# Wide attention layers in steps of two head pairs: matmuls grouped by array shape, values and heads taken out by ScalarE

## The chip, the core and the metric

The kernel runs on one NeuronCore of a Trainium2 chip. The metric is the device time of one execution in microseconds (us). Three runs of the kernel before took 1796.62, 1797.42 and 1799.19 us; the median, 1797.42 us, is what the change is measured against.

The engines work side by side, each through its own queue, in order, and meet only at semaphores: TensorE (PE, with its weight loads as PEld) multiplies and transposes, ScalarE (ACT) and VectorE (DVE) take results out of PSUM and do the elementwise work, GpSimd (POOL) works on SBUF, SyncE (SP) issues the transfers.

## The reference

A residual stream `x` of 8 batches x 256 tokens x 128 features (float32) goes through four layers, each an attention on a context and a feed-forward part:

```
x = x + xattn_i(layernorm(x), context);   x = x + ffn_i(layernorm(x))      i = 0..3
```

The change touches layers 1 and 3, whose attention has 16 heads of width 64. Per batch and head, with `n = layernorm(x)` and `c` the context:

```
q, k, v = n @ Wq, c @ Wk, c @ Wv          # 256 x 64 each
a = softmax(q @ k.T / 8 + mask)           # 256 x 256; layer 1 masks rows, layer 3 keys
out[:, head] = a @ v;     x = x + out @ Wout (+ bias in layer 1)
```

The other layers (attention 0 and 2 with narrow heads, the four feed-forward parts) are the same instructions before and after.

## The kernel before

Each engine runs the layers of a plan one after the other. The two wide layers ("rows" for layer 1, "keys" for layer 3) share `wide_tensor`, `wide_scalar`, `wide_vector` and `wide_pool`. Their unit is a pair of heads: a batch has 8 pairs, and `wide_parts` (L800) runs `step(part, b, t)` for t = 0 to 7, written out for the first and the last batch and as a hardware loop for the six between them. The order within each engine's step is written by hand; nothing else schedules.

What is done for one pair, with the letters used below:

- **Q** (`queries_keys`, L839 and L840): two 128x256 products with the full array give the pair's queries and keys in bank 7. ScalarE takes them to QK (L955).
- **S** (`scores`, L872): four products that use 64 rows of the array each, two at a time side by side, into two of four score banks. So two pairs can have scores in PSUM at once.
- VectorE adds the mask in place (L1049, 128x1024) and takes the negated row maxima (L1051).
- ScalarE does four exponentials (`exps`, L969, 128x256 each, sums by `accum_out`). VectorE inverts the sums (`inverses`, L1056), GpSimd multiplies (L1117, two pieces).
- **T** (`transposes`, L887): eight 128x128 transposes with the full array into banks 4 and 5. VectorE takes bank 4 (`copy_pt`, L1063), ScalarE bank 5 (L978).
- **W** (`weighted`, L909): four pairs of products that fill 64 columns of the array each, into half of bank 6. ScalarE takes the pair's heads to OT (`heads_out`, L985, 128x256).

Once per batch come **V** (`values`, L852, four products of 512 columns into bank 6, taken out by VectorE at L1031), the transposed layer norm of the next batch (`norm`, L829, bank 6, taken out at L1024) and the out product of the batch before (`out_product`, L860, 16 products into bank 5, added to x at L1038).

A float32 product stands in the profile as two passes, so that S is x8, Q is x2 and x2, W x8, V x2 and the out product x32; a transpose is one pass, T is x8.

In step t TensorE runs S(t), Q(t+2), W(t-3), T(t-2). S(t) needs the exponentials of pair t-2, since it writes over their scores. VectorE starts a step with the inverses of pair t-1, so its queue holds the mask of pair t until the exponentials of t-1 are done:

```
if behind or t >= 1:
    inverses(*back_by(b, t, 1))
maxima(b, t)
```

The functions that the change touches:

## Time and profile before

| | |
|---|---|
| median of three runs | 1797.42 us |
| the profiled execution | 1804.69 us, its span 1802.9 us |
| TensorE, weight loads | 1505.2 us (83%), 956.4 us |
| VectorE, ScalarE, GpSimd | 1081.5 us, 897.9 us, 714.2 us |
| wide layer 1 | scores from 248.0 us to the out product at 580.2 us of the span |
| wide layer 3 | the same steps, last out product from 1651.8 us |

The durations below come from the profiled execution. A row of a timeline gives start, duration from the first start to the last end, engine, line, operation, output <- input, shapes and count; `[x <-Y]` is idle time before it and what ended it. Ends of matmuls are modelled, so that the distance between two starts says more than a duration.

### The profile page before, as it was taken

The page shows a single profiled execution, that of the slowest core. Times are in us where ns is not written, and L with a number is a line of the kernel's source. Part 1 is how long each engine was busy: PE and PEld are TensorE (multiplying, and loading weights), DVE is VectorE, ACT ScalarE, POOL GpSimd, SP SyncE. Part 2 cuts the span into 40 slices and gives each one's busy share as a digit, 9 for nine tenths or more (in the row PEclk, how much of TensorE's full clock was granted, in tenths as well). Part 3 has the DMA queues.
Part 4 walks back from the last instruction along what each step waited for, and adds up shares of the span by engine and source line. Part 5 has one row for each costly group of instructions (what it writes and reads, how often), then busy time and mean ns, then how long its engine had stood idle before and what let it go on. Part 6 is the DMA issues. An engine that isn't in the chain of part 4 may idle for free.

```text
span 1802.9 us, 28544 instructions
## 1 busy us (share of the span) xinstructions
PE 1505.2 (83%) x9457; PEld 956.4 (53%) x9457; DVE 1081.5 (60%) x2348; ACT 897.9 (50%) x1947; POOL 714.2 (40%) x1039
## 2 busy tenths in 40 slices
PE   5877689999998576666676888699989999997798
PEld 2434346666665366666663444344456666665343
DVE  4444447777776577677774554334367777766443
ACT  1333346666665466565561444333356666663222
POOL 5442124444443577677773333100034444433000
PEclk9999799999999689888886999889999999998899
DMA  1006000000000000000000000000000000000000
GB/s 60 13 16 259 1 4 4 6 3 3 3 3 1 0 1 1 1 1 0 1 1 7 7 7 7 4 21 1 3 3 4 3 3 3 3 0 1 1 12 12
DMA packets 13668, 21.72 MB, mean 12 GB/s; under 512 B 3200, under 2 KB 10256, under 8 KB 13072
## 3 DMA queue, kind: packets, MB, share of 16 engines
q1 hardware_dynamic: 13584, 20.63, 3.3%
q8 instruction: 49, 0.80, 0.2%
q14 instruction: 35, 0.29, 0.1%
HBM read 19.58 MB, written 1.05 MB: 11 GB/s over the span
## 4 chain that ended last, share of the span: by engine, by line
PE 58%; DVE 20%; ACT 10%; issue 6%; POOL 5%; DVEq 0%; ACTq 0%; DMA 0%; SPq 0%; POOLq 0%
DVE sb_VP L649 5%; PE bank L1571 5%; ACT sb_both L969 5%; PE bank L909 5%; PE bank L887 5%; PE bank L872 4%; PE bank L384 3%; DVE bank L1049 3%; POOL sb_QT L733 3%; PE bank L1962 3%; PE bank L860 3%; PE bank L1782 3%; DVE sb_both L1741 3%; PE bank L839 2%; DVE sb_wneg L1051 2%
## 5 line engine op out<-in xcount | busy, mean ns | idle before, releaser
L1117 POOL TENSOR_TENSOR sb_both<-sb_both,sb_winv 128x512 f32<-128x512 f32 x256 | 261.1, 1042 | 362.7 <-DVE sb_winv L1056 362.7
L1669 POOL TENSOR_TENSOR sb_KM<-sb_OT 128x1024 f32<-128x1024 f32 x128 | 247.4, 1973 | 95.4 <-DVE sb_both L1741 91.4
L1571 PE MATMUL bank<-sb_ident,sb_both 128*128 128x128 f32 x1024 | 161.7, 324 | 106.7 <-DVE sb_both L1741 71.7
L969 ACT ACTIVATE sb_both<-bank,sb_wneg 128x256 f32<-128x256 f32 x512 | 235.6, 475 | 29.3 <-DVE sb_wneg L1051 29.0
L1741 DVE SCALAR_TENSOR_TENSOR sb_both<-sb_KM,sb_best,bank 128x1024 f32<-128x1024 f32 x128 | 159.7, 1271 | 98.8 <-ACT bank L1643 98.4
L1571 PEld LDWEIGHTS bank<-sb_ident,sb_both 128*128 128x128 f32 x1024 | 147.4, 171 | 124.4 <-DVE sb_both L1741 78.7
L649 DVE TENSOR_REDUCE sb_VP<-bank 128x8 f32<-128x2048 f32 (+1 forms) x64 | 111.1, 1757 | 100.0 <-PE bank L390 100.0
L1051 DVE TENSOR_REDUCE sb_wneg<-bank 128x4 f32<-128x1024 f32 x128 | 156.7, 1224 | 4.4
L909 PE MATMUL bank<-sb_QT,sb_VP 128*64 128x256 f32 x1024 | 138.8, 392 | 19.0 <-DVE sb_QT L1063 13.3
L1643 ACT ACTIVATE bank<-sb_KM 128x1024 f32<-128x1024 f32 x128 | 130.3, 1026 | 47.7 <-DVE sb_both L1741 31.6
L872 PE MATMUL bank<-sb_KM 64*128 64x256 f32 x1024 | 145.2, 402 | 4.9 <-ACT sb_both L969 4.9
L1199 POOL TENSOR_TENSOR sb_ntmp<-sb_rstd 128x2 f32<-128x2 f32 (+2 forms) x123 | 24.3, 197 | 304.3 <-DVE sb_rstd L209 300.1
L887 PE MATMUL bank<-sb_ident,sb_both 128*128 128x128 f32 x1024 | 139.8, 279 | 0.0
L887 PEld LDWEIGHTS bank<-sb_ident,sb_both 128*128 128x128 f32 x1024 | 110.0, 141 | 48.7 <-issue 36.2
L872 PEld LDWEIGHTS bank<-sb_KM 64*128 64x128 f32 x1024 | 88.1, 186 | 69.4 <-issue 57.6
L955 ACT ACTIVATE sb_KM<-bank 128x512 f32<-128x512 f32 x128 | 77.1, 602 | 78.9 <-PE bank L840 78.2
L978 ACT ACTIVATE sb_QT<-bank 128x512 f32<-128x512 f32 x128 | 76.5, 598 | 78.6 <-PE bank L887 78.4
L969 ACT ACTIVATION_READ_ACCUMULATOR sb_both<-bank,sb_wneg 128x1 f32 x512 | 106.3, 208 | 0.0
L909 PEld LDWEIGHTS bank<-sb_QT,sb_VP 128*64 128x64 f32 x1024 | 62.6, 136 | 80.1 <-issue 34.7
L1056 DVE RECIPROCAL sb_winv<-sb_wsum 128x4 f32<-128x4 f32 x128 | 22.7, 177 | 135.3 <-ACT sb_both L969 135.3
L384 PE MATMUL bank<-sb_QT,sb_outT 32*128 32x512 f32 x384 | 61.4, 712 | 50.8 <-POOL sb_QT L733 29.6
L1063 DVE COPY sb_QT<-bank 128x512 f32<-128x512 f32 x128 | 87.4, 683 | 25.5 <-PE bank L887 25.0
(257 smaller groups left out, 2766.2 us busy)
## 6 DMA issues: line engine op xcount, KB each, us to landing
sb_ctxT_in<-in_ctxT SPq DMA_DIRECT2D x32, 128.0 KB, 2.3
sb_F<-in_F SPq DMA_DIRECT2D x2, 1024.0 KB
sb_XO<-in_ctx SPq DMA_DIRECT2D x8, 128.0 KB, 2.1
sb_WQ<-in_WQ SPq DMA_DIRECT2D x2, 512.0 KB, 5.8
sb_WK<-in_WK SPq DMA_DIRECT2D x2, 512.0 KB, 6.8
sb_WV<-in_WV SPq DMA_DIRECT2D x2, 512.0 KB, 7.6
sb_WO<-in_WO SPq DMA_DIRECT2D x2, 512.0 KB, 8.9
sb_WKQ<-in_WKQ SPq DMA_DIRECT2D x1, 1024.0 KB, 9.5
```

What stands on the lines that cost most here:

```text
L384: pe.matmul(bank[r][:], q[rows], keys, start=True, stop=False)
L649: last = dve.tensor_reduce(to, src, AX, ALU.max, negate=True)
L872: last = pe.matmul(s[:, h, i, :], QK[rows, t, 0, i * P:(i + 1) * P], QK[rows, t, 1, :], start=True, stop=True)
L887: last = pe.transpose(bank[4 + i][:, n * P:(n + 1) * P], PRW[:, t % 4, h, i, kt * P:(kt + 1) * P], ident[:])
L909: last = pe.matmul(bank[6][rows, 0:SEQ], VW[:, kt, (2 * t + h) * 64:(2 * t + h + 1) * 64], PTW[:, t % 2, h, kt, :], start=kt == 0, stop=kt ...
L969: last = act.activation(PRW[:, t % 4, h, i, :], s[:, h, i, :], ACT.Exp, bias=wneg[:, t % 4, h, i:i + 1], accum_out=wsum[:, t % 4, h, i:i + 1])
L1051: dve.tensor_reduce(wneg[:, t % 4], s, AX, ALU.max, negate=True).then_inc(w_neg, 1)
L1117: pool.tensor_tensor(p, p, winv[:, t % 4, :, i:i + 1].broadcast_to([P, 2, SEQ]), ALU.mult).then_inc(w_norm, 1)
L1571: last = pe.matmul(weight_bank(c), gated[:, h % 4, c * P:(c + 1) * P], ident[:], is_transpose=True, start=(h == 0 and c % 4 == 0), stop=(h ...
L1643: act.activation(sig_bank(h), pairsum[:, h % 4, :], ACT.Sigmoid).then_inc(sig_ready, 1)
L1669: pool.tensor_tensor(dst, s[:, h, 0, :].unsqueeze(2).broadcast_to([P, NK, NK]), s[:, h, 1, :].unsqueeze(1).broadcast_to([P, NK, NK]), ALU. ...
L1741: dve.scalar_tensor_tensor(out=gated[:, h % 4, :], in0=pairsum[:, h % 4, :], scalar=best[:, t % 2, h, TOPK - 1:TOPK], in1=sig_bank(h), op0 ...
```

## The change

A step is now two pairs, `step(part, b, s)` with s = 0 to 3. TensorE issues both S first, then what uses the full array (norm, out product, V, T, Q, T, Q) and last both W of the two pairs before, into the two halves of bank 6. ScalarE takes the two pairs' heads in one instruction at the end of its step, and takes the values out instead of VectorE. The four exponentials of a pair are issued as two halves (`i`), between which take-outs stand. The transposed layer norm goes through bank 4, and VectorE's mask and maxima are separate calls that other work stands between.

```diff
-            def weighted(b, t):
...
+            def weighted(b, t, taken):
+                pe.wait_ge(w_v_out, A.values + taken)
+                for t in (t, t + 1):
+                    g = pair(b, t)
+                    for i in range(TPB):
+                        pe.wait_ge(w_pt[i], g + 1)
+                    if t % 2 == 0 and not known_below(g, 1):
+                        pe.wait_ge(w_ot, g)
+                    at = t % 2 * SEQ
...
-            def step(part, b, t):                          # TensorE
-                scores(b, t)
-                if t == 3 and behind:
-                    out_product(b - 1, PAIRS * b + 1)
-                if t < 6:
-                    queries_keys(b, t + 2)
...
-                    weighted(*back_by(b, t, 3))
-                    transposes(*back_by(b, t, 2))
-                    (values at t = 0, 3, 4, 7; norm at t = 5)
+            def step(part, b, s):
+                turned = back_by(b, 2 * s, 2) if behind or s >= 1 else None
+                scores(b, 2 * s)
+                scores(b, 2 * s + 1)
+                if s == 3 and more:
+                    norm(b + 1)
+                if s == 1 and behind:
+                    out_product(b - 1, PAIRS * b)
+                weighted_so_far = PAIRS * b + 2 * s - 2 if behind or s >= 2 else None
+                if s < 3:
+                    values(b, s + 1, weighted_so_far)      # waits for heads_out of the step before
+                elif more:
+                    values(b + 1, 0, weighted_so_far)
+                ahead = (b, 2 * s + 2) if s < 3 else (b + 1, 0) if more else None
+                if turned:
+                    transposes(turned[0], turned[1])
+                if ahead:
+                    queries_keys(ahead[0], ahead[1])
+                if turned:
+                    transposes(turned[0], turned[1] + 1)
+                if ahead:
+                    queries_keys(ahead[0], ahead[1] + 1)
+                if turned:
+                    weighted(turned[0], turned[1], 4 * b + min(s + 2, 5 if more else 4))
...
+            def values(b, u):                              # ScalarE, was VectorE
+                act.wait_ge(w_v, A.values + 4 * b + u + 1)
...
+                act.activation(VW[:, kt, half_ * GROUP:(half_ + 1) * GROUP], bank[6][:], ACT.Copy).then_inc(w_v_out, 1)
...
-                act.activation(OT[:, t, :], bank[6][:, 0:SEQ], ACT.Copy).then_inc(w_ot, 1)
+                act.activation(OT[:, t:t + 2, :], bank[6][:].rearrange("p (a n) -> p a n", a=2), ACT.Copy)\
+                   .then_inc(w_ot, 2)
...
+            def step(part, b, s):                          # ScalarE
+                if s == 1:
+                    exps(b, 2, 0)
+                    exps(b, 2, 1)
+                (values)
+                if turned:
+                    copy_pt(turned[0], turned[1])
+                if ahead:
+                    queries_keys(ahead[0], ahead[1])
+                exps(b, 2 * s + (s == 1), 0)
+                if turned:
+                    copy_pt(turned[0], turned[1] + 1)
+                if ahead:
+                    queries_keys(ahead[0], ahead[1] + 1)
+                exps(b, 2 * s + (s == 1), 1)
+                if s != 1:
+                    exps(b, 2 * s + 1, 0)
+                    exps(b, 2 * s + 1, 1)
+                if turned:
+                    heads_out(turned[0], turned[1])
...
+            def step(part, b, s):                          # VectorE
+                if turned:
+                    inverses(turned[0], turned[1] + 1)
+                (s == 3: take_context)
+                masked(b, 2 * s)
+                (s == 3: norm_out)
+                maxima(b, 2 * s)
+                if turned and s != 1:
+                    copy_pt(turned[0], turned[1])
+                masked(b, 2 * s + 1)
+                if turned and s != 1:
+                    copy_pt(turned[0], turned[1] + 1)
+                maxima(b, 2 * s + 1)
+                if s == 1:
+                    if behind:
+                        add_out(b - 1)
+                    inverses(b, 2)
+                    copy_pt(b, 0)
+                    copy_pt(b, 1)
+                else:
+                    (s == 0: norm_stats; s == 2: normalise)
+                    inverses(b, 2 * s)
```

Lines in brackets sum up lines of the same effect. How the order moves, for the third and second step of the last batch. On TensorE before, two steps (t = 4 and 5) stood as S, Q, W, T, V, then S, Q, W, T:

```order
L872 MATMUL bank<-sb_KM 128x256 x4
L839 MATMUL bank<-sb_xnT,sb_WQ 128x256
L840 MATMUL bank<-sb_ctxT,sb_WK 128x256
L909 MATMUL bank<-sb_QT,sb_VP 64x256 x4
L887 MATMUL bank<-sb_ident,sb_both 128x128 x8
L852 MATMUL bank<-sb_WV,sb_ctxT 128x512
L872 MATMUL bank<-sb_KM 128x256 x4
L839 MATMUL bank<-sb_xnT,sb_WQ 128x256
L840 MATMUL bank<-sb_ctxT,sb_WK 128x256
L909 MATMUL bank<-sb_QT,sb_VP 64x256 x4
```

The same two pairs on TensorE now, one step (the lines of the changed file: 873 scores, 852 values, 890 transposes, 839 and 840 queries and keys, 907 weighted):

```order
L873 MATMUL bank<-sb_KM 128x256 x8
L852 MATMUL bank<-sb_WV,sb_ctxT 128x512
L890 MATMUL bank<-sb_ident,sb_both 128x128 x8
L839 MATMUL bank<-sb_xnT,sb_WQ 128x256
L840 MATMUL bank<-sb_ctxT,sb_WK 128x256
L890 MATMUL bank<-sb_ident,sb_both 128x128 x8
L839 MATMUL bank<-sb_xnT,sb_WQ 128x256
L840 MATMUL bank<-sb_ctxT,sb_WK 128x256
L907 MATMUL bank<-sb_QT,sb_VP 64x256 x8
```

The array's shape (64 rows, full, 64 columns) changes three times in a step of two pairs, where it changed four times a pair. ScalarE in the same stretch before, two steps of one pair:

```order
L955 ACTIVATE sb_KM<-bank 128x512
L985 ACTIVATE sb_OT<-bank 128x256
L978 ACTIVATE sb_QT<-bank 128x4x128
L969 ACTIVATE sb_both,sb_wsum<-bank,sb_wneg 128x256 x4
L955 ACTIVATE sb_KM<-bank 128x512
L985 ACTIVATE sb_OT<-bank 128x256
L978 ACTIVATE sb_QT<-bank 128x4x128
L969 ACTIVATE sb_both,sb_wsum<-bank,sb_wneg 128x256 x4
```

And ScalarE now (976 values, 983 transposed weights, 954 queries and keys, 967 exponentials, 991 heads):

```order
L976 ACTIVATE sb_VP<-bank 128x512
L983 ACTIVATE sb_QT<-bank 128x4x128
L954 ACTIVATE sb_KM<-bank 128x512
L967 ACTIVATE sb_both,sb_wsum<-bank,sb_wneg 128x256 x2
L983 ACTIVATE sb_QT<-bank 128x4x128
L954 ACTIVATE sb_KM<-bank 128x512
L967 ACTIVATE sb_both,sb_wsum<-bank,sb_wneg 128x256 x6
L991 ACTIVATE sb_OT<-bank 128x512
```

Two of the eight exponentials stand between the two groups of take-outs, six behind the last of them.

## Rows read from the trace of the kernel before

**Rows 1.** Windows: stretch, its length, busy time of engines, granted clock, DMA.

```profile
73.00:93.00 20.00, 16.26 (x158) 8.57 (x154) 10.09 (x22) 8.19 (x8) 7.89 (x22) 0.91 0.05 14
117.00:179.00 62.00, 48.53 (x501) 25.14 (x499) 28.35 (x54) 26.17 (x24) 18.32 (x47) 1.00 0.51 192
366.00:407.00 41.00, 40.49 (x267) 26.53 (x266) 30.47 (x51) 27.28 (x88) 19.04 (x30) 1.00 0.01 3
```

**Rows 2.** The chain that ended last, 297 to 600 us: start, length, engine, line.

```profile
299.24 3.77 PE bank L860 x32
...
497.12 0.69 DVE sb_VP L1031
...
505.20 3.77 PE bank L860 x32
...
545.83 3.77 PE bank L860 x32
```

**Rows 3.** Timeline of TensorE, 458.5 to 476 us.

```profile
458.71 1.13 PE L872 MATMUL bank<-sb_KM 64*128 64x256 f32 x8
459.78 0.70 PE L839 MATMUL bank<-sb_xnT,sb_WQ 128*128 128x256 f32 x2
...
460.84 1.08 PE L909 MATMUL bank<-sb_QT,sb_VP 128*64 128x256 f32 x8
461.85 1.09 PE L887 MATMUL bank<-sb_ident,sb_both 128*128 128x128 f32 x8
462.88 1.13 PE L872 MATMUL bank<-sb_KM 64*128 64x256 f32 x8
463.94 3.84 PE L860 MATMUL bank<-sb_WO,sb_OT 128*128 128x128 f32 x32
467.61 0.60 PE L839 MATMUL bank<-sb_xnT,sb_WQ 128*128 128x256 f32 x2
...
469.59 1.09 PE L887 MATMUL bank<-sb_ident,sb_both 128*128 128x128 f32 x8
470.52 1.02 PE L852 MATMUL bank<-sb_WV,sb_ctxT 128*128 128x512 f32 x2
471.47 1.14 PE L872 MATMUL bank<-sb_KM 64*128 64x256 f32 x8
```

**Rows 4.** TensorE inside one scores block: timelines that begin one pass later each.

```profile
459.03 0.60 PE L872 MATMUL bank<-sb_KM 64*128 64x256 f32 x4
...
459.25 0.60 PE L872 MATMUL bank<-sb_KM 64*128 64x256 f32 x4
```

**Rows 5.** Timeline of ScalarE, 540.5 to 544.5 us.

```profile
540.70 0.60 ACT L978 ACTIVATE sb_QT<-bank 128x512 f32<-128x512 f32 x1 [0.69 <-PE bank L887]
541.20 0.47 ACT L969 ACTIVATE sb_both<-bank,sb_wneg 128x256 f32<-128x256 f32 x1
...
542.10 0.48 ACT L969 ACTIVATE sb_both<-bank,sb_wneg 128x256 f32<-128x256 f32 x1
...
542.90 0.22 ACT L969 ACTIVATION_READ_ACCUMULATOR sb_both<-bank,sb_wneg 128x1 f32 x1
```

**Rows 6.** Timeline of VectorE, 563.8 to 570.6 us.

```profile
565.20 1.21 DVE L1049 TENSOR_TENSOR bank<-bank,sb_rowpen 128x1024 f32<-128x1024 f32 x1
566.44 1.22 DVE L1051 TENSOR_REDUCE sb_wneg<-bank 128x4 f32<-128x1024 f32 x1
567.58 0.68 DVE L1063 COPY sb_QT<-bank 128x512 f32<-128x512 f32 x1
569.66 0.18 DVE L1056 RECIPROCAL sb_winv<-sb_wsum 128x4 f32<-128x4 f32 x1 [1.40 <-ACT sb_both L969]
```

**Rows 7.** Timeline of all engines at the layer's start, 242 to 262 us.

```profile
248.04 1.14 PE L872 MATMUL bank<-sb_KM 64*128 64x256 f32 x8
...
250.89 1.28 ACT L969 ACT_TABLE_LOAD   x1
...
254.48 2.04 POOL L1117 TENSOR_TENSOR sb_both<-sb_both,sb_winv 128x512 f32<-128x512 f32 x2 [12.79 <-DVE sb_winv L1056]
```

**Rows 8.** Timeline of TensorE at the layer's end, 575 to 586 us.

```profile
580.24 3.84 PE L860 MATMUL bank<-sb_WO,sb_OT 128*128 128x128 f32 x32 [0.47 <-ACT sb_OT L985]
```

More of the change, by code:

```diff
@@ L800, in wide_parts @@
         def wide_parts(eng, step):
-            for t in range(PAIRS):
-                step("first", 0, t)
+            for s in range(PAIRS // 2):
+                step("first", 0, s)
             with eng.Fori(1, BATCH - 1) as b:
-                for t in range(PAIRS):
-                    step("loop", b, t)
-            for t in range(PAIRS):
-                step("last", BATCH - 1, t)
+                for s in range(PAIRS // 2):
+                    step("loop", b, s)
+            for s in range(PAIRS // 2):
+                step("last", BATCH - 1, s)
         def back_by(b, t, n):
@@ L889, in transposes @@
                     last.then_inc(w_turned, 1)
-            def weighted(b, t):
-                g = pair(b, t)
-                for i in range(TPB):
-                    pe.wait_ge(w_pt[i], g + 1)
-                if not known_below(g, 1):
-                    pe.wait_ge(w_ot, g)
-                if t in (0, 4):
-                    pe.wait_ge(w_v_out, A.values + 4 * b + (2 if t == 0 else 4))
-                elif t in (1, 2):
-                    pe.wait_ge(w_v_out, A.values + 4 * b + t + 2)
-                elif t in (3, 5, 6) and not (isinstance(b, int) and b == BATCH - 1):
-                    if t == 3:
-                        pe.wait_ge(w_ln_out, A.batches + b + 2)
-                    else:
-                        pe.wait_ge(w_v_out, A.values + 4 * b + t)
-                for kt in range(TPB):
-                    for h in range(2):
-                        rows = slice(64 * h, 64 * h + 64)
-                        last = pe.matmul(bank[6][rows, 0:SEQ], VW[:, kt, (2 * t + h) * 64:(2 * t + h + 1) * 64],
-                                         PTW[:, t % 2, h, kt, :], start=kt == 0, stop=kt == TPB - 1)
-                last.then_inc(w_av, 1)
@@ L913, in step @@
[L913 to L934 removed]
+            def weighted(b, t, taken):
[7 more added lines that the diff above has]
+                    at = t % 2 * SEQ
+                    for kt in range(TPB):
+                        for h in range(2):
+                            rows = slice(64 * h, 64 * h + 64)
+                            last = pe.matmul(bank[6][rows, at:at + SEQ], VW[:, kt, (2 * t + h) * 64:(2 * t + h + 1) * 64],
+                                             PTW[:, t % 2, h, kt, :], start=kt == 0, stop=kt == TPB - 1)
+                    last.then_inc(w_av, 1)
@@ L1023, in norm_out @@
                     dve.wait_ge(w_qk, A.pairs + PAIRS * b)
[L1024 to L1031 removed]
+                dve.tensor_copy(xnT[:], bank[4][:, 0:SEQ]).then_inc(w_ln_out, 1)
             def add_out(b):
@@ L1111, in wide_pool, with step, pair @@
         def wide_pool(pool, A):
-            def step(part, b, t):
+            def step(part, b, s):
+                for t in (2 * s, 2 * s + 1):
+                    pair(part, b, t)
+            def pair(part, b, t):
                 g = A.pairs + PAIRS * b + t
```

111 lines of the change are left out of this document (41 added, 70 removed).

## The prediction

> **What bounds the kernel now.** I read the windows of the wide layer first, then the chain that ended last, then TensorE's timeline of one batch, then ScalarE's and VectorE's. In a window of 41 us TensorE is busy 40.49 us at a granted clock of 1.00, VectorE 30.47, ScalarE 27.28, GpSimd 19.04 [rows 1]: TensorE is the bound, and the others have over 10 us of slack a batch. The chain gives the period. The out product, once a batch, starts at 299.24 and, five batches on, at 505.20 us: 41.19 us each; the next takes 40.63 [rows 2]. The 0.56 us between these is a wait for VectorE's take-out of the values, the row of L1031 [rows 2].
>
> TensorE's timeline shows what fills a batch. From one scores block to the next: S takes 1.07 us (458.71 to 459.78), Q 1.06, W 1.01, T 1.03, together 4.17 [rows 3]. Inside a block, starts are 0.22 apart (0.216 unrounded from four passes) [rows 4], so S, Q and W are four such distances, 0.86 to 0.87 each. T and V together take 1.88 from 469.59 to 471.47 with one change of shape behind them [rows 3], so T is 0.87 and V 0.86. So 3.47 us of a pair's 4.17 is passes and 0.70 goes to four changes between 64 rows, the full array and 64 columns, 0.18 each on average.
>
> **The change part by part.**
>
> *Changes of shape.* A pair had four, a step of two pairs now has three: eight become three, 5 x 0.18 = 0.9 us saved a step, 3.6 a batch. The change from W (64 columns) straight to S (64 rows) stands in no row. Bounds: 0, if only the full array is costly to enter, and 0.36, two changes in one; I take 0.18, which both neighbours have. It moves the time little, as will be seen: in three of four steps TensorE has a wait there.
>
> TensorE's own work from the second S of a step to that of the next is then: S 0.86 twice, V 0.86, T 0.87 twice, Q 0.87 twice, W 1.73, that is 7.8, and 3 x 0.18: 8.35 us. The step with the out product adds 3.57 (463.94 to 467.61 less 0.10 of the change [rows 3]): 11.92. The step with the norm adds 0.22.
>
> *ScalarE's queue.* This is what I expect to bind three of four steps. The second S of a step overwrites the scores of the second pair before, so it waits for that pair's last exponential, and that stands behind two groups of take-outs in ScalarE's queue. I follow the loop from the end of that exponential (time 0). TensorE starts S after 0.05, S with its change 1.07, the first product behind a change 0.10 longer, V 0.86, T 0.87, first Q 0.87, its last product ends 0.16 after its distance: 3.98. Then ScalarE alone: handoff 0.04; take-out of Q and K 0.50 (the distance from a 128x512 take-out to what follows, 540.70 to 541.20 [rows 5]); two exponentials 0.90 (541.20 to 542.10); take-out of transposed weights 0.50; second Q and K 0.50 (the second Q's product ended at 5.7, before ScalarE gets there); six exponentials, which is 1.92 for four (541.20 to 543.12 [rows 5]) and 0.90: 2.82. Together 5.26. The loop is 3.98 + 5.26 = 9.25 us, against 8.35 of TensorE's own work. TensorE gets its second W done at about 7.4 of that and then waits near 0.9 before the second S.
>
> *The three values' take-outs and the heads on ScalarE.* V's copy (VectorE 0.69 [rows 2], on ScalarE 0.50 of its queue) comes at 2.2 to 2.7, the first transposed take-out 3.1 to 3.6; ScalarE would be idle until the first Q at 4.0. So this is hidden with 0.4 to spare, and the 0.56 us wait for VectorE goes. The heads' take-out, now 0.6 for two pairs, ends at about 0.5 of the next loop, and V, which waits for it, starts at 1.2: hidden by 0.6. If either cover were gone, the step would be up to 0.5 longer.
>
> *VectorE.* It starts at 0.04 with the inverses, and its distances are 1.24 for a mask, 1.14 for maxima, about 0.6 for a copy [rows 6]. Mask, maxima, copy, mask, copy, maxima end at about 6.3, with the copies waiting for nothing longer than 0.1; ScalarE asks for the second pair's maxima at 7.3. Hidden by 1.0. The layer norm's statistics and the context copy lie behind or in that slack. GpSimd needs 2.04 for a pair [rows 7] and delivers the second one 2.3 after time 0; its T is due at 4.8. Hidden.
>
> *The step with the out product* (s = 1). ScalarE issues exponentials of the first pair at its start, only two are left behind the second Q, and TensorE's 11.92 us is longer than the loop. It binds there.
>
> A batch is then 9.25 + 11.92 + 9.25 + 9.47 = 39.9 us, against 41.19: 1.3 less, far from the 3.6 + 0.56 that TensorE alone would gain.
>
> *A layer.* Six intervals between out products: before 205.96 + 40.63 = 246.6, now 6 x 39.89 = 239.3, so -7.2. Start: before, the first S is at 248.04 and the out product at 299.24, 51.2 us. Now V's copy and a Q's stand ahead of the table load of 1.28 [rows 7], and the first pair's exponentials end later: second S of step 1 at 10.15, then 10.4 (its transposes wait for VectorE's late copy), 9.25, 9.47, 9.25 and 1.07: 49.6, so -1.5. End: before 34.41 (545.83 to 580.24 [rows 2, 8]). Now 11.92 + 9.25 - 1.07, then the last pair's exponentials, GpSimd, transposes, W, heads in series, 13.5: 33.6, so -0.8. A layer gains 9.5 us, and layer 3 has the same steps: 19 us. The profiled execution took 1804.69 us (span 1802.9 and 1.8 around it), 7.3 above the median; since none of the terms hangs on that, I take them off the median: 1797.4 - 19 = 1778 us.
>
> **What the Trainium skill says to this.** The rows above have the take-outs from PSUM split between two engines, VectorE the busier one [rows 1]. The Trainium skill ("TensorEngine Tiling (Array Packing)", Performance Considerations, PSUM Bottleneck) warns that packing the array makes its products faster but not their evacuation, and wants both ScalarE and VectorE used for it. By that rule, moving values to the engine whose queue is the loop is a step the wrong way. The sum stays at 1778 by the rows, where the copy falls in an idle stretch; by the rule it would be the third rival below. The same page (Tiling Modes, Key Properties) says that a change of tiling mode drains TensorE and gives no price; the 0.18 us comes from the rows.
>
> **The rivals.**
>
> *TensorE binds everywhere.* If ScalarE's take-outs overlap more closely than in these rows, the steps are 8.35, 11.92, 8.35, 8.57: 37.2 a batch, 4.0 less than before. Six intervals 23.4 us, start and end as above: 25.7 a layer, 1746 us. For it: ScalarE is busy 27 of 41 us [rows 1], its work is not more than before. Against: the order of its queue, which I followed entry by entry, leaves no such overlap; even if all between the two Qs were free, its queue from the second Q gives 9.1.
>
> *The values' copy gets into the loop.* If V comes over 0.4 us late (it waits for the heads' take-out, with 0.6 to spare), ScalarE meets the first Q with the copy still ahead of it, and three steps a batch are up to 0.5 us longer: 1.5 x 16 batches = 24 us, 1778 + 24 = 1802, slower than before. It decides at 0.43 us a step, where three steps have eaten the 1.3. For it: three things now stand in series on one bank (heads, values, both W). Against: both margins come from measured distances.
>
> *The clock.* TensorE was busy 40.49 of 41 us at clock 1.00; now it waits 0.9 in three steps of four. Elsewhere in this trace the clock does fall: 0.91 over 20 us with TensorE busy 16.26, which is 3.6 us at 1.2 in place of 2.4 GHz; but it stayed at 1.00 over 62 us in which TensorE was busy 48.53 [rows 1]. If one such stretch came in each of 16 batches, each would lose half its work, 1.8 us: 29 us, 1807. It decides at 11 stretches. With TensorE busy about 93%, more than in those 62 us, I hold it unlikely. The Trainium skill ("TensorE: Matmul & The Clock Gate", HAM oscillation) describes such a fall when a loop leaves TensorE waiting in every round; the row with 48.53 of 62 us does not follow it.
>
> *No difference to be seen*: delays of 0.3 to 0.4 a step that I don't see eat the gain, 1794 to 1801.
>
> **How the numbers follow.** My case 0.72, within it 1766 to 1790 (0.25 us a step either way is 12 us). TensorE bound or most of the way there 0.11; the values' copy 0.08; the clock 0.04; nothing to be seen 0.05. This kernel's measurement tells changes from about 0.2% (3.6 us). So faster 0.83, same 0.06, slower 0.11. The range goes down to 1758, part of the way to 1746, and up to 1796, which leaves out 0.2.
>
> **What the changed profile would show.** Right: out products in the loop about 39.9 apart; S, S, V, T, Q, T, Q, W, W on TensorE with changes only at three places, W to S under 0.36; TensorE idle 0.8 to 1.0 ahead of the second S, released by ScalarE's exponentials, in steps 0, 2 and 3 and not in step 1; no wait for a take-out of values; clock 1.00 through both layers. Wrong: no idle time there (first rival), V or the first W released by ScalarE's copies (second), a granted clock under 1.00 between the layer's first and last out product (third). If the chain of waits in a step runs through VectorE's maxima or GpSimd, I have mis-sized a slack of 1 us or more.

## The result, and the profile after

Measured side by side, the changed kernel took 1790.31 us in the median of six runs (1783.90 to 1791.40), the kernel before 1797.80 us (1795.53 to 1799.19): a ratio of 0.9954, with a 95% interval of 0.9938 to 0.9970. It is faster, as forecast, and inside the range of 1758 to 1796, but by 7.5 us where 19 were forecast. The profiled execution took 1790.68 us (span 1788.5), against 1804.69 us (span 1802.9) before: 14 us. So two things want an explanation: 14 instead of 19 in the traces, and 7.5 instead of 14 in the times.

The page of the changed kernel, TensorE's and ScalarE's shares and two groups (busy time, mean ns of one | idle time before and what ended it):

```profile
PE 1472.7 (82%) x9445; PEld 975.6 (55%) x9457; DVE 1039.1 (58%) x2284; ACT 906.6 (51%) x1947; POOL 712.9 (40%) x1039
...
L873 PE MATMUL bank<-sb_KM 64*128 64x256 f32 x1024 | 142.2, 402 | 33.6 <-ACT sb_both L967 33.6
```

TensorE is busy 32.5 us less than before, over twice what the span lost: 33.6 us of idle time stands in front of the scores, all of it ended by ScalarE's exponentials, where that group had 4.9 us before. The window of 41 us inside layer 1 that [rows 1] show for the kernel before, and the longer stretch around it. A row gives the stretch, its length, the busy time of TensorE, its weight loads, VectorE, ScalarE and GpSimd, and the granted clock:

```profile
366.00:407.00 41.00, 39.12 (x276) 28.25 (x274) 27.88 (x46) 28.73 (x93) 19.96 (x30) 1.00 0.01 3
...
300.00:570.00 270.00, 255.08 (x1780) 183.70 (x1780) 184.01 (x296) 186.89 (x591) 127.24 (x184) 1.00 0.01 3
```

TensorE is now idle 1.9 us in 41, at a granted clock of 1.00 throughout. TensorE's timeline of one batch, to be held against [rows 3], shows where:

```profile
466.53 1.95 PE L907 MATMUL bank<-sb_QT,sb_VP 128*64 128x256 f32 x16
468.41 2.00 PE L873 MATMUL bank<-sb_KM 64*128 64x256 f32 x16
470.34 1.12 PE L852 MATMUL bank<-sb_WV,sb_ctxT 128*128 128x512 f32 x2
471.30 1.04 PE L890 MATMUL bank<-sb_ident,sb_both 128*128 128x128 f32 x8
...
474.95 1.95 PE L907 MATMUL bank<-sb_QT,sb_VP 128*64 128x256 f32 x16
476.83 1.14 PE L873 MATMUL bank<-sb_KM 64*128 64x256 f32 x8
478.59 1.13 PE L873 MATMUL bank<-sb_KM 64*128 64x256 f32 x8 [0.63 <-ACT sb_both L967]
...
488.08 1.14 PE L873 MATMUL bank<-sb_KM 64*128 64x256 f32 x8 [0.63 <-ACT sb_both L967]
...
497.40 1.14 PE L873 MATMUL bank<-sb_KM 64*128 64x256 f32 x8 [0.63 <-ACT sb_both L967]
```

At 468.41, the step behind the out product (s = 2), both S stand in one block (x16). In the other three steps (s = 3, 0 and 1) the second S waits 0.63 us for exponentials of the step before. From second S to second S it is 9.49 us (478.59 to 488.08, the step with the norm) and 9.32 us (to 497.40). ScalarE's timeline of the step in between:

```profile
480.99 0.60 ACT L976 ACTIVATE sb_VP<-bank 128x512 f32<-128x512 f32 x1 [2.04 <-PE bank L852]
481.87 0.60 ACT L983 ACTIVATE sb_QT<-bank 128x512 f32<-128x512 f32 x1 [0.27 <-PE bank L890]
482.73 0.60 ACT L954 ACTIVATE sb_KM<-bank 128x512 f32<-128x512 f32 x1 [0.27 <-PE bank L840]
483.23 0.47 ACT L967 ACTIVATE sb_both<-bank,sb_wneg 128x256 f32<-128x256 f32 x1
...
484.12 0.61 ACT L983 ACTIVATE sb_QT<-bank 128x512 f32<-128x512 f32 x1
484.60 0.62 ACT L954 ACTIVATE sb_KM<-bank 128x512 f32<-128x512 f32 x1
485.08 0.50 ACT L967 ACTIVATE sb_both<-bank,sb_wneg 128x256 f32<-128x256 f32 x1
...
487.78 0.67 ACT L991 ACTIVATE sb_OT<-bank 128x512 f32<-128x512 f32 x1
```

From 482.73 on nothing is idle: take-out, two exponentials, two take-outs, six exponentials (485.08 to 487.78, 0.45 each), and 0.30 later, at 488.08, TensorE starts the second S. ScalarE's queue is what the step lasts for, though ScalarE is busy only 28.73 of 41 us. The values' take-out (480.99) stands in a stretch in which ScalarE waits for TensorE before and behind it.

The chain of waits of the layer, to be held against [rows 2]: start, length, engine, line.

```profile
257.22 2.08 PE bank L873 x8
...
277.96 1.13 PE bank L873 x8
...
287.49 1.13 PE bank L873 x8
...
296.81 1.14 PE bank L873 x8
297.94 3.77 PE bank L860 x32
...
457.28 1.14 PE bank L873 x8
...
498.54 3.77 PE bank L860 x32
...
538.50 3.77 PE bank L860 x32
...
572.28 3.85 PE bank L860 x32
```

Out products are (498.54 - 297.94) / 5 = 40.12 us apart, the last pair of them 39.96, where it was 41.19 and 40.63. The layer as the prediction cut it:

| part of a wide layer, us | before | forecast | after | gained (forecast) |
|---|---|---|---|---|
| first S to first out product | 51.20 | 49.6 | 50.88 | 0.3 (1.5) |
| six intervals of out products | 246.6 | 239.3 | 240.6 | 6.0 (7.2) |
| to the last out product | 34.41 | 33.6 | 33.78 | 0.6 (0.8) |
| sum | 332.2 | 322.5 | 325.2 | 7.0 (9.5) |

The gains in brackets are the prediction's own; from the lengths beside them they are 1.6, 7.3 and 0.8, 9.7 in all.

Layer 3 goes the same way: from its first S to the last pass of its last out product it is 335.72 us before and 328.67 after (layer 1, measured so: 335.76 and 328.79). That is 14 us for both. The last out product of the kernel before starts at 1648.4 us; the 1651.8 us given for it is where its last weights are loaded.

What lies between the two wide layers is the same code in both kernels. Its window, from the last pass of layer 1's last out product to layer 3's first S, in three profiled executions, of the kernel before, of the changed kernel, and of the changed kernel on a later occasion:

```profile
583.80:1316.24 732.44, 547.88 (x3455) 381.43 (x3453) 417.78 (x1072) 339.88 (x392) 328.19 (x352) 0.87 0.01 4
```

```profile
575.85:1308.86 733.01, 548.87 (x3450) 383.16 (x3453) 416.59 (x1071) 340.60 (x393) 327.62 (x349) 0.87 0.01 4
```

```profile
575.69:1301.45 725.76, 541.30 (x3454) 380.57 (x3452) 416.83 (x1071) 340.44 (x393) 327.62 (x349) 0.88 0.01 4
```

The third is 7.2 us shorter than the second, with the same instructions and, within 0.3 us, the same busy time on VectorE, ScalarE and GpSimd; only TensorE is busy 7.6 us less, and its granted clock is higher. In the clock's records, TensorE is at 1.2 instead of 2.4 GHz for 191.1 us of that stretch in the first two executions and for 170.7 us in the third. This part of the program moves by as much as the measured difference, and the change doesn't touch it.

### The profile page after: what moved, and what is told of

Read it like the earlier page. It is cut to its first block, busy times and chain, and to the rows that moved or that the text cites. A ratio compares the mean times of both kernels' runs of the same rounds, so it can differ in the third digit from the quotient of the medians.

```text
span 1788.5 us, 28862 instructions
## 1 busy us (share of the span) xinstructions
PE 1472.7 (82%) x9445; PEld 975.6 (55%) x9457; DVE 1039.1 (58%) x2284; ACT 906.6 (51%) x1947; POOL 712.9 (40%) x1039
## 4 chain that ended last, share of the span: by engine, by line
PE 55%; DVE 18%; ACT 13%; issue 7%; POOL 5%; DVEq 0%; ACTq 0%; DMA 0%; SPq 0%; POOLq 0%
ACT sb_both L967 7%; DVE sb_VP L649 5%; PE bank L1600 5%; PE bank L873 5%; PE bank L384 3%; PE bank L860 3%; PE bank L852 3%; PE bank L890 3%; POOL sb_QT L733 3%; PE bank L1811 3%; PE bank L1991 3%; DVE sb_both L1770 3%; PE bank L390 2%; PE bank L1819 2%; DVE bank L1063 2%
## 5 line engine op out<-in xcount | busy, mean ns | idle before, releaser
L1600 PE MATMUL bank<-sb_ident,sb_both 128*128 128x128 f32 x1024 | 161.7, 324 | 106.9 <-DVE sb_both L1770 71.7
L1600 PEld LDWEIGHTS bank<-sb_ident,sb_both 128*128 128x128 f32 x1024 | 147.3, 171 | 124.9 <-DVE sb_both L1770 79.0
L873 PE MATMUL bank<-sb_KM 64*128 64x256 f32 x1024 | 142.2, 402 | 33.6 <-ACT sb_both L967 33.6
L890 PEld LDWEIGHTS bank<-sb_ident,sb_both 128*128 128x128 f32 x1024 | 120.2, 143 | 49.5 <-issue 22.6
L890 PE MATMUL bank<-sb_ident,sb_both 128*128 128x128 f32 x1024 | 135.8, 276 | 6.5 <-POOL sb_both L1146 4.2
L907 PE MATMUL bank<-sb_QT,sb_VP 128*64 128x256 f32 x1024 | 124.8, 386 | 0.0
L967 ACT ACTIVATION_READ_ACCUMULATOR sb_both<-bank,sb_wneg 128x1 f32 x512 | 119.0, 232 | 0.0
L976 ACT ACTIVATE sb_VP<-bank 128x512 f32<-128x512 f32 x64 | 38.3, 599 | 116.8 <-PE bank L852 116.8
L907 PEld LDWEIGHTS bank<-sb_QT,sb_VP 128*64 128x64 f32 x1024 | 67.8, 136 | 48.5 <-issue 21.1
```

The source lines that it names most:

```text
L873: last = pe.matmul(s[:, h, i, :], QK[rows, t, 0, i * P:(i + 1) * P], QK[rows, t, 1, :], start=True, stop=True)
L890: last = pe.transpose(bank[4 + i][:, n * P:(n + 1) * P], PRW[:, t % 4, h, i, kt * P:(kt + 1) * P], ident[:])
L907: last = pe.matmul(bank[6][rows, at:at + SEQ], VW[:, kt, (2 * t + h) * 64:(2 * t + h + 1) * 64], PTW[:, t % 2, h, kt, :], start=kt == 0, s ...
L967: last = act.activation(PRW[:, t % 4, h, i, :], s[:, h, i, :], ACT.Exp, bias=wneg[:, t % 4, h, i:i + 1], accum_out=wsum[:, t % 4, h, i:i + 1])
L1600: last = pe.matmul(weight_bank(c), gated[:, h % 4, c * P:(c + 1) * P], ident[:], is_transpose=True, start=(h == 0 and c % 4 == 0), stop=(h ...
```

## The experiments

Two questions are tested: what makes the step last as long as it does (theory: the order of ScalarE's queue; rivals: TensorE's own work, the values' take-out), and where the missing gain went (theory: executions differ in a stretch that both kernels share; rival: the change itself costs something outside the loop).

**Both kernels again.** The kernel before against itself, and the changed kernel three more times, each on an occasion of its own.

> The kernel before, unchanged, against itself. In the profiled executions the change saved 14.3 us of span (1802.9 to 1788.5), of which 14.0 lie in the two wide layers; the medians of the timed runs differ by 7.5 only. Theory A (the profiled execution of before was a slow one, outside the wide layers, by about 7 us): this profile and the timed runs show the wide layers at 41.19 us a batch again, and spans that scatter by several us with the granted clock or the waits of the feed-forward layers; a second profile can come out anywhere from 1794 to 1805. Rival B (the profiler itself costs the kernel before 7 us, and the one after nothing): the profiled execution is again near 1804 and the timed ones near 1797.

> The changed kernel, unchanged, timed again beside the kernel before on one chip. Theory A: 1783 to 1792, a ratio of 0.993 to 0.997, the spread of single runs (1783.9 to 1791.4 so far) as large as the gain, and 40.12 us a batch in the profile whatever the time. Rival B: the timed runs stay near 1790 within 1 us.

> The changed kernel, unchanged, on the chip of these runs, for a comparison with the three beside it and a third ratio to the kernel before: 0.9917 to 0.997 by the two so far (1790.3 against 1797.8, 1789.1 against 1803.0). Both profiles have 328.7 us from the first scores to the last out product of each wide layer, against 335.8 before, so 14 us in all; what differs between executions should lie in the stretches whose code did not change, 728 to 733 us between the wide layers.

> The changed kernel again, for a ratio on this chip and for the scatter: 328.7 us from first scores to last out product in each wide layer, and between the wide layers 725 to 733 us, by 0.35 us for each us that the granted clock is at half there (191.1 and 733.0, 177.5 and 728.4, 170.7 and 725.8 so far). The ratio to the kernel before comes out between 0.990 and 0.996.

The kernel before against itself: 1800.44 us, 0.9991 (0.9981 to 1.0001); its profiled execution took 1802.69 us, 2.3 above that median and not 7, so the rival by which profiling slows this kernel by 7 us doesn't hold. The changed kernel:

| occasion | changed | before, beside it | ratio (95%) | middle stretch in its trace |
|---|---|---|---|---|
| first | 1790.31 | 1797.80 | 0.9954 (0.9938 to 0.9970) | 733.0 |
| second | 1789.07 | 1803.03 | 0.9929 (0.9917 to 0.9941) | 732.2 |
| third | 1782.94 | 1799.60 | 0.9921 (0.9895 to 0.9947) | 725.8 |
| fourth | 1789.92 | 1800.50 | 0.9942 (0.9922 to 0.9962) | 732.9 |

The differences are 7.5, 14.0, 16.7 and 10.6 us, 12.2 in the mean; the second ratio is just outside the expected 0.993 to 0.997. In all four traces the wide layers take 328.5 to 328.9 us each; what moves is the middle, and the stretch ahead of layer 1 (245.7 to 249.2 us), which the change doesn't touch either. Two traces of the kernel before have 732.4 and 728.4 us in the middle (191.1 and 177.5 us at the lower clock), and 248.0 and 249.4 ahead of layer 1. So the 7.5 us was the smallest of four readings of one gain. Why an execution spends more or less time at the lower clock there isn't shown by any run.

**One wide layer alone.** Both kernels cut off behind layer 1's attention (what is left is attention 0, its feed-forward part and wide layer 1).

```diff
-    build(nc, w, out, len(LAYERS))
+    build(nc, w, out, 3)
```

> The kernel before cut after its third part (narrow attention, first feed-forward, wide layer 1; the other five are left out and x is written then). No feed-forward layer with a toggling clock comes behind the wide layer. Theory A: the time scatters by under 1 us, and the pair of this and the next kernel shows the wide layer's gain by itself. It should be about 600 us.

> The changed kernel cut in the same way (five parts left out). Theory A: 7.0 us less than the cut kernel before (0.3 at the start, 6.0 in six batch periods, 0.6 at the end, as in the two profiles), which for two layers would be 14 us; what is missing from it in the full kernel's timed medians is then lost outside the wide layers. Rival C (the timed runs see less of the gain in the wide layers than the profiled ones): 3.5 to 4 us less.

Measured: 591.28 us (588.59 to 591.76) and 582.58 us (582.05 to 584.88), 8.7 us apart, spans 590.0 and 580.6. The rival, half the gain or less per layer, is out by the medians and by the traces, though four executions of each leave the difference uncertain by some 2 us. It is over the 7.0 expected. Out products are 41.20 and 40.09 us apart, so the loop gives what it gave in the whole kernel. 1.4 us of the rest is at the layer's end, where the last interval of the kernel before is 35.8 us here and 34.4 there, with 3.4 us at 1.2 GHz in it that the whole kernel didn't have. Another 1.0 us is at the start: the changed kernel's 6.8 us at the lower clock lie 2.4 us earlier here, and from the second S of step 1 to that of step 3 it takes 19.8 us, not 20.7.

**The values back on VectorE**, all else as changed.

```diff
-                if s < 3:
-                    values(b, s + 1)                       # ScalarE
...
+                maxima(b, 2 * s)                           # VectorE
+                if s != 1 and (s < 3 or more):
+                    values(*((b, s + 1) if s < 3 else (b + 1, 0)))
...
+                    inverses(b, 2)
+                    values(b, 2)
```

> The changed kernel, but the values are taken out by VectorE again (V's copy behind the first pair's maxima, in step 1 behind the inverses). My account (V's copy falls into an idle stretch of ScalarE, and the loop runs from the second S over V, T and the first Q to ScalarE's queue): ScalarE's loop is untouched, but on VectorE the copy of 0.6 now stands ahead of the first transposed copy and the second mask, whose slack is 1.0 us; batch period 40.1 to 40.4 us against 40.12, time within 5 us of the changed kernel. Rival (moving the values is what costs, as the second rival of the prediction had it): the period falls by 0.5 us for each of three steps, to 38.6.

Measured: 1798.83 us, 0.9994 (0.9979 to 1.0009), wide layers 334.0 and 333.9 us, out products 40.84 apart. TensorE's timeline, and VectorE's:

```profile
487.27 1.06 PE L890 MATMUL bank<-sb_ident,sb_both 128*128 128x128 f32 x8 [0.36 <-DVE sb_QT L1076]
...
492.70 1.14 PE L873 MATMUL bank<-sb_KM 64*128 64x256 f32 x8 [0.55 <-ACT sb_both L967]
```

```profile
485.85 0.67 DVE L1041 COPY sb_VP<-bank 128x512 f32<-128x512 f32 x1
486.45 0.67 DVE L1076 COPY sb_QT<-bank 128x512 f32<-128x512 f32 x1
487.05 1.22 DVE L1059 TENSOR_TENSOR bank<-bank,sb_rowpen 128x1024 f32<-128x1024 f32 x1
```

The values' copy on VectorE pushes the copy of transposed weights back, and with it the bank that the second T writes: 0.36 us on TensorE in this step and about 0.2 in the two others that wait, which ends in ScalarE's loop. So the take-out by ScalarE is worth 0.72 us a batch, 5 us a layer; the regrouping without it gives 0.35 us a batch. The expected 40.1 to 40.4 was too low, since this wait was not counted, and the time, expected within 5 us of the changed kernel, is 15.9 above that kernel's 1782.94 of the same occasion. In the traces the two wide layers are 10.7 us longer, and the stretch between them, which both kernels share, 5.5 us (731.3 against 725.8).

**Exponentials issued earlier.** In steps 0, 2 and 3 two exponentials now stand ahead of the first group of take-outs, two between the groups, and four, not six, behind the last.

```diff
+                early = behind and s != 1
+                if early:
+                    exps(b, 2 * s, 0)
                 if turned:
                     copy_pt(turned[0], turned[1])
                 if ahead:
                     queries_keys(ahead[0], ahead[1])
-                exps(b, 2 * s + (s == 1), 0)
+                exps(b, 2 * s + (s == 1), 1 if early else 0)
...
-                exps(b, 2 * s + (s == 1), 1)
+                if not early:
+                    exps(b, 2 * s + (s == 1), 1)
```

> The changed kernel with one thing moved: in steps 0, 2 and 3 ScalarE issues the first pair's two halves of exponentials one place earlier each (the first ahead of the first transposed take-out, the second between the first and the second group), so that four, not six, stand behind the second Q's take-out. My account (ScalarE's queue binds three of four steps, TensorE waits 0.63 there): the idle 0.3 + 0.3 us of ScalarE ahead of the first take-outs is filled and the loop falls from 9.3 to 8.5 us, under TensorE's own 8.7; the waits before the second S go and a batch takes 38.1 to 38.5 us in place of 40.12, 13 to 16 us a layer less, 1790 - 30 = 1760 us. Rival (the loop is bound by TensorE and VectorE's chain of mask, copy, mask, copy, maxima): the period stays within 0.3 of 40.1.

Measured: 1762.36 us, 0.9814 (0.9788 to 0.9840); 38.57 us between out products. TensorE's timeline:

```profile
468.93 2.00 PE L873 MATMUL bank<-sb_KM 64*128 64x256 f32 x16
...
474.58 0.63 PE L890 MATMUL bank<-sb_ident,sb_both 128*128 128x128 f32 x4 [0.25 <-ACT sb_QT L983]
...
477.91 2.00 PE L873 MATMUL bank<-sb_KM 64*128 64x256 f32 x16
```

The wait ahead of the second S is gone (S is x16), and a smaller one stands ahead of the second half of T, for the take-out that now comes later. Same instructions on every engine, only their order in ScalarE's queue differs: 1.55 us a batch, more than the whole change brought (1.07), and 20.6 us less than the changed kernel of the same occasion. This shows that the queue's order bound the step. The rival, a loop bound by TensorE and VectorE's chain (within 0.3 of 40.1), is out. 38.57 is just above the expected 38.1 to 38.5.

**The two W apart**, one behind each group, with everything else as changed: TensorE has five changes of shape in a step instead of three.

```diff
                 if ahead:
                     queries_keys(ahead[0], ahead[1])
+                if turned:
+                    weighted(turned[0], turned[1], taken, (0,))
                 if turned:
                     transposes(turned[0], turned[1] + 1)
                 if ahead:
                     queries_keys(ahead[0], ahead[1] + 1)
                 if turned:
-                    weighted(turned[0], turned[1], taken)
+                    weighted(turned[0], turned[1], taken, (1,))
```

> The changed kernel with the grouping of the two W undone: the first pair's W stands between the first Q and the second T, so that a step has five changes of shape in place of three, and its 0.86 us of W comes ahead of the second Q. My account (TensorE has 0.63 us of idle time in three of four steps, a change costs 0.18): the first pair's W waits for both its transposed copies, which come 0.1 to 0.2 late; ScalarE reaches the second Q 0.5 to 1.2 us later than now, since W's 0.86 and two changes of 0.36 stand ahead of it; the period grows by 0.5 to 1.0 in each of three steps and 0.4 to 0.7 in step 1, 42 to 43.5 us a batch, slower than before by 10 to 35 us. Rival (grouping by shape is what the change is worth, and place does not matter): only the two changes count, 0.36 in step 1 and nothing elsewhere, 40.5 us.

Measured: 1837.70 us, 1.0209 (1.0191 to 1.0226); 43.68 us between out products. TensorE's timeline:

```profile
493.01 1.08 PE L907 MATMUL bank<-sb_QT,sb_VP 128*64 128x256 f32 x8
494.02 1.09 PE L890 MATMUL bank<-sb_ident,sb_both 128*128 128x128 f32 x8
494.95 0.60 PE L839 MATMUL bank<-sb_xnT,sb_WQ 128*128 128x256 f32 x2
...
497.58 1.14 PE L873 MATMUL bank<-sb_KM 64*128 64x256 f32 x8 [0.58 <-ACT sb_both L970]
...
499.48 1.13 PE L873 MATMUL bank<-sb_KM 64*128 64x256 f32 x8 [0.76 <-ACT sb_both L970]
```

The W between the groups delays the second Q by its 1.0 us, ScalarE's six exponentials stand behind that Q's take-out, and both S of the next step come late. A batch grew by 3.56 us, 0.89 a step in the mean, just above the expected 42 to 43.5. The rival by which only the two changes of shape would count (40.5) is out. That the second Q's place sets the loop fits these rows; this edit also moves a W and adds two changes, and doesn't part them.

**The exponentials' table early.** One exponential of a single column at the layer's start, so that the table is loaded before the scores are there.

```diff
             act.wait_ge(stage_done, A.stages)
+            act.activation(warm[:, A.number:A.number + 1], ident[:, 0:1], ACT.Exp)
             queries_keys(0, 0)
```

The start of layer 1 in the changed kernel, all engines, for comparison with [rows 7]:

```profile
247.06 2.00 PE L873 MATMUL bank<-sb_KM 64*128 64x256 f32 x16
...
251.63 1.28 ACT L967 ACT_TABLE_LOAD   x1
...
255.40 1.13 PE L873 MATMUL bank<-sb_KM 64*128 64x256 f32 x8 [2.60 <-ACT sb_both L967]
...
257.22 2.08 PE L873 MATMUL bank<-sb_KM 64*128 64x256 f32 x8 [0.69 <-ACT sb_both L967]
...
264.06 1.04 PE L890 MATMUL bank<-sb_ident,sb_both 128*128 128x128 f32 x8
```

The window behind that wait, in the changed kernel and in the kernel before:

```profile
256.80:263.60 6.80, 6.38 (x20) 4.30 (x21) 5.62 (x7) 3.34 (x12) 5.69 (x13) 0.50 0.00 1
```

```profile
256.80:263.60 6.80, 4.31 (x31) 2.71 (x29) 3.44 (x6) 5.15 (x19) 3.38 (x10) 1.00 0.00 1
```

TensorE waits 2.60 us for the first exponentials, and from 256.8 us on, 1.4 us after that wait ends, it runs 6.8 us at 1.2 GHz: 20 passes in 6.38 busy us. Before, the longest wait there was 1.50 us and the clock stayed at 1.00.

> The changed kernel and one exponential of a column, whose result nobody reads, at the start of each wide layer on ScalarE, so that the activation table (1.28 us) is loaded while ScalarE waits for the first product. The changed kernel's start gained 0.3 us a layer in place of the 1.5 that I had forecast: TensorE waits 2.60 us for the first exponentials, and then the granted clock is at half for 6.8 us (256.8 to 263.6), which the kernel before did not have there. My account: the load costs 1.3 us and the fall of the clock 3.2 us a layer, so 1.3 us a layer less if the clock falls all the same, up to 4.5 if it does not; 3 to 9 us in all against the changed kernel. Rival (the start is bound by VectorE's masks and maxima, the clock has nothing to do with the wait): under 0.5 us a layer and the half-clock stretch stays.

Measured: 1781.95 us, 0.9890 (0.9864 to 0.9917); the wide layers take 326.4 us each, 2.0 to 2.5 less than in the four traces of the changed kernel. TensorE at the layer's start:

```profile
254.88 1.13 PE L874 MATMUL bank<-sb_KM 64*128 64x256 f32 x8 [1.60 <-ACT sb_both L968]
```

The wait is 1.00 us shorter, and the time at 1.2 GHz is 3.4 us instead of 6.8. From the first S to the first out product it is 48.6 us where it was 50.9, 1.0 less from the wait and 1.2 from behind it. The rival (under 0.5 us a layer) is out. Of the 6.6 us that its span is shorter than the changed kernel's of the same occasion, 4.6 lie in the wide layers, the rest in stretches that no edit touches.

Layer 3 of the same execution shows what the fall costs. The stretch from the second S of step 1 to that of step 3, in layer 1 and in layer 3, and one wait in it in layer 3:

```profile
256.69:276.28 19.59, 18.87 (x116) 12.50 (x116) 13.06 (x19) 13.46 (x44) 11.08 (x22) 0.91 0.00 1
```

```profile
1314.63:1334.21 19.58, 17.22 (x117) 11.85 (x117) 13.06 (x19) 13.46 (x44) 10.33 (x21) 1.00 0.00 1
```

```profile
1320.38 1.06 PE L891 MATMUL bank<-sb_ident,sb_both 128*128 128x128 f32 x8 [1.82 <-DVE sb_QT L1082]
```

In layer 3 the clock never falls, and the stretch is no shorter: the second T waits 1.82 us for VectorE's copy and starts 5.75 us behind the second S, as in layer 1. So 3.4 us at the lower clock are hidden in that wait. In the changed kernel, with 6.8 us, the same T starts 6.84 us behind the second S (264.06 - 257.22): 1.1 us later than the copy would let it, and the stretch is 1.1 us longer (20.74 us). The expectation's price of 3.2 us for the fall was too high.

**Finer order**: one exponential ahead of the first take-out and one behind it, instead of two ahead.

```diff
+                if early:
+                    exps(b, 2 * s, 0, (0,))
                 if turned:
                     copy_pt(turned[0], turned[1])
+                if early:
+                    exps(b, 2 * s, 0, (1,))
                 if ahead:
                     queries_keys(ahead[0], ahead[1])
```

> The kernel with exponentials issued earlier (38.57 us a batch), and the first of its early exponentials ahead of the first transposed take-out and the second behind it, so that bank 5 is taken 0.45 us earlier. There TensorE's second transposes still wait 0.25 to 0.34 us for that take-out in three of four steps. If that wait is all that is left above TensorE's own work: 37.7 us a batch and 14 us less, 1748. Rival (then ScalarE's queue behind the second Q binds again, since it has no idle time left): 38.3 to 38.6.

Measured: 1769.19 us, 0.9817 (0.9786 to 0.9848), and 38.57 us between out products, as with two ahead. TensorE's timeline:

```profile
474.51 0.70 PE L839 MATMUL bank<-sb_xnT,sb_WQ 128*128 128x256 f32 x2 [0.20 <-ACT sb_KM L954]
```

T no longer waits, but the second Q now does, for the take-out of bank 7 behind the second exponential. The expected 37.7 was a miss and the rival's 38.3 to 38.6 came true: the two take-outs and two exponentials take the same time in front of the second Q in either order.

**Both together**, the finer order and the early table.

> Both of these edits: early exponentials in finer pieces, and the table loaded early. The sum of the two, 1740 to 1750 us, if they do not meet in one place; they touch different stretches (the first steps of a layer, and the steps of the loop).

Measured: 1761.12 us (1754.77 to 1766.63), 0.9789 (0.9766 to 0.9812), the lowest median here, with wide layers of 316.8 and 316.3 us, about 2 us less each than with the finer order alone. Its interval overlaps that of the two kernels with early exponentials. The expected 1740 to 1750 had counted on a gain from the finer order that did not come.

## Why the prediction was right in its mechanism and wrong in its size

Mis-sized were the start of the layer, where the prediction put the lower clock at nothing (1.3 us a layer), and the loop, whose steps it made up to 0.1 us too short (1.2 us a layer). The step from the trace's gain to the median failed beyond them.

*Changes of shape.* Held. The 16 passes of W take 1.88 us to the next S (466.53 to 468.41), of which 1.73 are passes: the change from 64 columns to 64 rows costs 0.15, inside the bounds of 0 and 0.36. All three changes of a step together are 0.54 us, as forecast: 0.15 there, 0.20 behind S and 0.10 behind the first V (1.93 and 0.96 us, against 1.73 and 0.86 of passes), 0.09 behind the last Q and K.

*ScalarE's queue.* Held, nearly entry by entry. Forecast was a loop of 3.98 us to the first take-out of queries and keys and 5.26 us from there. The rows have 3.97 (488.08 to the take-out at 492.05) and 5.35 (to 497.40). It binds in three steps of four, and TensorE's wait ahead of the second S is the one forecast: the two S start 1.76 us apart (476.83 to 478.59), of which eight passes are 0.86, so 0.90 us is idle. The row's 0.63 counts from a modelled end. The miss is 0.1 a step at the end: from the first of the last six exponentials to the second S it is 3.00 us, not 2.87, mostly since TensorE starts 0.12 after the last sum is read, not 0.05. The prediction names steps 0, 2 and 3 as those with the wait ahead of the second S; the loop of those steps ends in the S of the next, so the rows have it in 3, 0 and 1.

*The step with the out product.* TensorE-bound, no wait in it, as forecast. With the step behind it it takes 21.31 us (457.28 to 478.59) for 21.17. With 9.49 for 9.47 and 9.32 for 9.25 a batch is 40.12 and not 39.89: 1.2 us a layer.

*The values and the heads.* Held: ScalarE's copy of the values waits 2.04 us before it starts and is followed by idle time. The second rival (in one place the prediction calls it the third) was that this copy gets into the loop. The experiment with the values on VectorE turned it round: there the kernel is slower by 0.72 us a batch. The Trainium skill ("TensorEngine Tiling (Array Packing)", PSUM Bottleneck) asks for both engines to share the evacuation. Here both do in either kernel. That this would speak against the move was the prediction's reading and is not in that rule; what decided was at which point of each queue the copy stands, not the engines' shares.

*VectorE's slack.* Forecast 1.0 us, in the rows 0.8: the second pair's maxima end at 485.2 us, ScalarE comes to that pair at 485.98. Not on the path.

*The start of the layer: the term that was mis-sized most.* Forecast -1.5 us (-1.6 by its own lengths), measured -0.3. The second S of step 1 comes 10.16 us behind the first S (257.22 - 247.06), where 10.15 was forecast. The next two steps take 20.74 us (to 277.96) for 19.65, and there the 6.8 us at the lower clock lie, which the prediction had put at nothing. They are the excess: with 3.4 us or none at the lower clock, in the two layers of the early table, the same two steps take 19.6, and with the 6.8 us placed earlier, in the layer alone, 19.8. The prediction had looked for a fall of the clock in the loop and given it 0.04, and it had priced the wait at the start without asking what a wait of 2.60 us does to the clock. The loop with waits of 0.63 stayed at 1.00, so the rival was wrong in its place, and its mechanism was there, once a layer. The Trainium skill ("TensorE: Matmul & The Clock Gate", HAM oscillation) tells of such a fall in a loop that in every round waits longer for its data than it computes. The loop here waits 0.9 us in steps of 9.3 and is no such case; nor is the prediction's row with 48.53 busy us of 62, whose longest wait is 2.1 us, at a clock of 1.00. That the wait of 2.60 us brings the fall at the layer's start is likely, since the fall was shorter or absent where this wait was shorter, but one layer with the same wait (layer 3 with the two W apart) had 3.4 us of it and not 6.8.

*The end of the layer.* -0.6 for -0.8: 33.78 us for 33.6.

*From the trace to the median.* The start (1.3 us a layer too little by the prediction's own lengths), the loop (1.2) and the end (0.2) leave 14 us of 19. The second step that failed is "since none of the terms hangs on that, I take them off the median". The terms don't hang on it, but the median does: the stretch between the wide layers differs by 7 us between executions of one kernel, and the one ahead of them by 3. The kernel before was at 1797.8 us in that comparison while its profiled execution had taken 1804.69. The changed kernel's was at 1790.3 and its profiled execution at 1790.68. That the runs at 1797 had a shorter middle is likely, but only profiled executions have a trace, so it isn't shown. What the timed executions do show is a clock over the whole span: of 55 of the kernel before on the later occasions, the 17 under 1799 us had 0.934 in the mean and the 21 over 1802 us had 0.929. Over four occasions the difference is 12.2 us, near the 14 of the traces, so 7.5 was partly a matter of luck, as 16.7 was.

*The rivals.* TensorE did not bind everywhere (it waits in three steps of four), the values' copy did not get into the loop, and the clock fell in the changed kernel's wide layers only at their start. That there is no difference to be seen is ruled out by all four intervals.

## What to carry to other kernels

- When matmuls are grouped to save changes of shape, follow the queue of the engine that takes the results out, entry by entry, from the last thing that releases TensorE back to itself. Here the grouping saved 3.4 us of changes a batch (8 x 0.70 less 4 x 0.54) and 1.07 arrived, and issuing exponentials earlier in one queue then gave 1.55 more.
- At the start of a stage, add up what stands ahead of the first result that TensorE waits for. A table load there was paid in the wait (1.0 us a layer) and, with a longer time at the lower clock behind it, in 1.2 us more.
- Compare the lengths of the changed stretches in the two traces beside the medians, and look how much an unchanged stretch moves between executions before reading a difference of some tenths of a per cent.

## What the runs showed of the hardware that was not expected

- At the layer's start, with waits of TensorE of 0.69, 2.60 and mostly 0.69 us, the fall to 1.2 GHz lasted 6.8 us in all eight layers of the four traces of the changed kernel, and 6.8 and 3.4 us in the two layers with the W apart. With 0.69, 1.60 and 0.69 us (the early table) it lasted 3.4 us in layer 1 and there was none in layer 3, and with 0.95, 1.50 and 1.00 us in the kernel before there was none. The loop, with a wait in three steps of four, had none over 270 us.
- In unchanged code, 20.4 us more at 1.2 GHz went with 7.2 us more time: 0.35 us for each, less than the 0.5 that would be lost if TensorE bound all of it. The rate isn't fixed: with the W apart and with the early table that stretch has 187.7 us at the lower clock in both, and takes 728.1 and 731.5 us.
- Exponentials of 128x256 with their sums start 0.45 us apart, six in a row too, although the duration shown for each grows from 0.50 to 0.54 us. Distances between starts are the measure, on ScalarE as on TensorE.
- Two more changes of shape in each of four steps are 1.4 us a batch at 0.18 each. Splitting the two W cost 3.56 us, so that by this estimate most of the price was the place of the work in the order and not the changes.
